# A decoder layer on one core: row pairs ahead of the K moves, all scans inside the unit loop, and the feed-forward's first batch begun in its last two units

## The chip, the cores and the metric

The kernel runs on one core of a Trainium2 chip. The metric is the device time of one execution in microseconds; lower is better. All tensors are float32 unless said otherwise.

## The reference

`x` has 4 batches of 256 rows of 256. Three blocks are added to it in turn:

```python
x = x + attention(layernorm(x), Wq, Wk, Wv, Wo)         # 32 heads of 64, 8 K/V heads, rope, causal
x = x + ssm(ctx_1024, z=layernorm(x), ...)              # selective scan over L = 1024, 256 channels, 16 states
x = x + feed_forward(layernorm(x), wq_gate, wq_up, wq_down, scales)   # 256 -> 704 -> 256, int weights
```

The scan, for each of 256 channels and 16 states, along each batch's 256 steps:

```python
state = state * exp(d_t * A) + (d_t * u_t) * B_t
y_t = sum over states of state * C_t;  y = (y + D * u) * silu(z)
```

`z` is the normalised result of the attention; the scan itself doesn't depend on it, so it can run beside the attention. The feed-forward's integer weights are dequantised as `(w - 128) * scale`.

## The kernel before, in words

Instructions are written for each engine in order, with semaphores; there is no planner. Work goes in 32 **units**, a unit being one K/V head of one batch with its four query heads (unit u is batch u // 8, head u % 8). The loop runs over u = -2 to 31 on every engine; in unit u the engines do, for that or a later unit:

- TensorE: `transpose_p(u, 0)`, `scores(u + 2)`, `transpose_p(u, 1)` and `(u, 2)`, a fill of K, V or the transposed x where `mid_fill` has one, `out_project(u - 2)`, `replicate(u)` and `values(u)`, then the fill of q for u + 4 (L1116).
- VectorE: `rope(q, u + 3)` (L754), `reciprocals(u + 1)` (L773), `negmax(u + 2)` (L765), then one item of the scan, with K's rope and `scale_attn(u)` (L872) between its steps, then the unit's other items.
- ScalarE: `copy_pt(u, 0)` (L543), the unit's first decay (L569), `copy_pt(u, 1)` and `(u, 2)`, `exps(u + 2)` for two heads (L536), `copy_rep(u)` (L550), `widen(u + 1)`, `exps` for the other two heads, the unit's other decays.
- POOL: `add_rope(q, u + 3)` (L432), then `add_y` for the items of unit u - 1 (L443, L450), then `add_rope(k, ...)` where u % 4 is 0.
- SyncE: `move_k` (L302), which spreads K over four row groups by DMA, sixteen DMAs for four units; `next_bc`, which loads the rows B and C of a pair (L309, L316).

An **item** is one of 32 vectors v (state v // 2, channel half e = v % 2) over all of L or over half of it. It takes three instructions on VectorE: `drive` (L835), the scan (L843) and `times_c` (L849); one on ScalarE, its decay; and a DMA on POOL that adds the result to y. `hc_done` counts `times_c`. An `add_y` waits for the landing of the addition before it on the same e and the same part of y; a `drive` waits for the addition that last read its part of `state`. B and C rows are in two buffers by n % 2, so pair n + 2 is loaded once pair n has been used.

In the kernel before, v = 0 to 19 are whole, one in each of units 3 to 22. Then come the first halves of v = 20 to 31, two in a unit (23 to 28), then their second halves: three, three and two in units 29 to 31, and the last four beside the feed-forward. The second halves' decays are written into `wq` and `xt_all`, which are free once all fills are done; POOL sets zeros in them first (`decay_b`, L482):

```python
if u == UNITS - 4:
    pool.wait_ge(proj_done, len(FILLS))
    ...
        nc.gpsimd.memset(z, 0.0).then_inc(decay_b, 1)
```

After the loop the feed-forward runs by batches. `gate_z(b)` (L983) multiplies y by silu(z), and waits for all additions to that half of y; TensorE transposes it, `sum_x2(b)` adds it to x1, `norm_x2`, `transpose_x2`, `copy_x2t` and `split_x2` prepare the input, then come `gate_up` (L1309), `gates`, `hidden` and `down` (L1324).

Of the kernel before, what the change touches and what calls it, by code (L numbers as in the profile page):

```python
# [45 lines left out]
WHOLE = 20  # L46
ITEMS = [(v, 0, L) for v in range(WHOLE)]
ITEMS += [(v, 0, L // 2) for v in range(WHOLE, 2 * NS)]
ITEMS += [(v, L // 2, L) for v in range(WHOLE, 2 * NS)]
FIRST_B = 2 * NS  # L50
PER_UNIT = [0] * 3 + [1] * WHOLE + [2] * 6 + [3, 3, 2]
IN_LOOP = sum(PER_UNIT)
DECAYS_B = {UNITS - 4: 3, UNITS - 3: 4, UNITS - 2: 5}
# [51 lines left out]

def region(i):


    if i < WHOLE:
        return slice(0, L)  # L110
    r = (i // 2) % 2
    return slice(r * L // 2, (r + 1) * L // 2)


def decoder_layer(nc, x, ctx_t, wqkv_t, wo_t, cos_t, sin_t, inproj_t, ssm_par, xproj_t, dtproj_t,
                  wgate_t, wup_t, wdown_t, s_gate, s_up, s_down, bc_scratch, out):
    ctx = ExitStack()
    with ctx:
# [73 lines left out]
        xt_flat = xt_all[:].rearrange("p k l -> p (k l)").rearrange("p (i n) -> p i n", n=L // 2)  # L192

        def decay_of(i):
            if i < FIRST_B:
                return decay[:, i % 2, region(i)]
            k = i - FIRST_B
            return wq_flat[:, k, :] if k < 8 else xt_flat[:, k - 8, :]
# [24 lines left out]
        y_in = [sem(f"y_in{e}") for e in range(EB)]  # L223
        y_b = [sem(f"y_b{e}") for e in range(EB)]
# [3 lines left out]
        ln_bn, ln_stat, ln_var, ln_rstd, ln_x = (sem(n) for n in ("ln_bn", "ln_stat", "ln_var", "ln_rstd", "ln_x"))  # L228
        xt_ps, xt_sb = sem("xt_ps"), sem("xt_sb")
# [27 lines left out]
        def _(sp):  # L257
# [47 lines left out]
            def load_bc(n):  # L305

                hi = L if n < WHOLE // 2 else L // 2
# [12 lines left out]
            def next_bc(i):  # L320

                if i % 2 == 0:
                    return
                sp.wait_ge(hc_done, i + 1)
                n = ITEMS[i][0] // 2 + 2
                if n < NS and i < FIRST_B:
                    load_bc(n)
                if n < NS and (i >= FIRST_B or WHOLE - 4 < i < WHOLE):
                    load_bc_b(n)
# [59 lines left out]
        def _(pool):  # L389
# [8 lines left out]
            def x_rstd(b):  # L398
# [6 lines left out]
                nc.gpsimd.tensor_tensor(r, r, half[:, b * TB:(b + 1) * TB], ALU.pow).then_inc(ln_rstd, 1)  # L405

# [29 lines left out]
            def add_y(i):  # L436

                (v, lo, hi), e = ITEMS[i], i % 2
                pool.wait_ge(hc_done, i + 1)
                if i < FIRST_B:  # L440
                    if i >= 2:
                        pool.wait_ge(y_in[e], 16 * (i // 2))
                    nc.gpsimd.dma_start(y[:, e, lo:hi], state[:, e, region(i)], accum_op=ALU.add  # L443
                                        ).then_inc(y_in[e], 16)
                else:
                    if i < FIRST_B + 2:
                        pool.wait_ge(y_in[e], 16 * (WHOLE // 2))
                    else:
                        pool.wait_ge(y_b[e], 16 * ((i - FIRST_B) // 2))
                    nc.gpsimd.dma_start(y[:, e, lo:hi], state[:, e, region(i)], accum_op=ALU.add  # L450
                                        ).then_inc(y_b[e], 16)
# [18 lines left out]

            for u in range(-2, UNITS):
# [4 lines left out]
                if u == -1:  # L476
                    x_rstd(1)
                if u == UNITS - 4:
                    pool.wait_ge(proj_done, len(FILLS))
                    for t in (wq_flat, xt_flat[:, 0:4, :]):  # L480
                        z = t.rearrange("p i (b s) -> p (i b) s", s=S)[:, :, 0:1]
                        nc.gpsimd.memset(z, 0.0).then_inc(decay_b, 1)  # L482
# [4 lines left out]
                if u == UNITS - 4:  # L487
                    x1_rstd(0, LAST, 1)
# [3 lines left out]
            def ffn_rstd(b, step):  # L492
                pool.wait_ge(st2_done, b * TB + TB)
                nc.gpsimd.tensor_tensor(rstd2[:], mv2[:, :, 1], eps[:], ALU.add).then_inc(p_chain, 1)
                pool.wait_ge(p_chain, step)
                nc.gpsimd.tensor_tensor(rstd2[:], rstd2[:], half[:, 0:TB], ALU.pow).then_inc(r2_done, 1)

            ffn_rstd(0, 2)
            add_y(IN_LOOP)
            add_y(IN_LOOP + 1)  # L500
            ffn_rstd(1, 3)
            add_y(IN_LOOP + 2)
            add_y(IN_LOOP + 3)
            x1_rstd(LAST, B, 4)
            ffn_rstd(2, 5)
            ffn_rstd(3, 6)
# [3 lines left out]
        def _(act):  # L510
# [49 lines left out]
            def decays(i):  # L560

                (v, lo, hi), e = ITEMS[i], i % 2
                if i < 2:
                    act.wait_ge(zero_done, e + 1)
                elif i < FIRST_B:
                    act.wait_ge(decay_free, i - 1)
                elif i == FIRST_B:
                    act.wait_ge(decay_b, 2)
# [45 lines left out]
            def unit(u):  # L614
# [3 lines left out]
                todo = [i for i in items(u) if i < FIRST_B]  # L618
# [10 lines left out]
                if f and f[0] == "x":  # L629
                    copy_x(f[1])  # L630
                if u >= 0:
                    copy_rep(u)
                if -1 <= u < UNITS - 1:
# [3 lines left out]
                for i in todo[1:]:  # L637
                    decays(i)
                at = FIRST_B + sum(n for w, n in DECAYS_B.items() if w < u)
                for i in range(at, at + DECAYS_B.get(u, 0)):  # L640
# [17 lines left out]
                if u == UNITS - 2:  # L658
                    act.wait_ge(r1_done, 2)
                    silu_z(0)  # L660

# [9 lines left out]
            def copy_x2t(b):  # L671
                act.wait_ge(x2t_ps, b + 1)
                nc.scalar.activation(xh2_t[:, 0, :, :], ps_r[:, 0, :].rearrange("p (k s) -> p k s", k=KT),
                                     ACT.Copy).then_inc(x2t_sb, 1)

            def gates(b):
                for i in range(HT):
# [7 lines left out]
            def ffn(b, last):  # L685
                if not last:
                    silu_z(b + 1)
                gates(b)
# [6 lines left out]
            copy_x2t(0)  # L695
            act.wait_ge(ffn_in, 16 * 8)
            ffn(0, False)
            act.wait_ge(r1_done, 4)
# [6 lines left out]
        def _(dve):  # L705
# [114 lines left out]
            def drive(i):  # L820

                (v, lo, hi), e = ITEMS[i], i % 2
                n = v // 2
                if i < FIRST_B:
                    dve.wait_ge(bc_in[n % 2], (n // 2 + 1) * 32)
                else:
                    dve.wait_ge(bc_b[n % 2], ((n - WHOLE // 2) // 2 + 1) * 32)
                dve.wait_ge(ssm_ready, 1 + 2 * (e + 1))
                if 2 <= i < WHOLE + 4:
                    dve.wait_ge(y_in[e], 16 * (min(i, WHOLE) // 2))  # L830
                elif WHOLE + 4 <= i < FIRST_B + 4:
                    dve.wait_ge(y_in[e], 16 * (i // 2 - 1))
                elif i >= FIRST_B + 4:
                    dve.wait_ge(y_b[e], 16 * ((i - FIRST_B) // 2 - 1))
# [3 lines left out]
            def scan(i):  # L838

                s_i = state[:, i % 2, region(i)]  # L840
# [4 lines left out]
            def times_c(i):  # L845

                (v, lo, hi), s_i = ITEMS[i], state[:, i % 2, region(i)]
# [67 lines left out]
            def unit(u):  # L915

                todo = items(u)
                if u + 3 < UNITS:
# [7 lines left out]
                if u + 2 < UNITS:  # L926
# [468 lines left out]
```

## Time and profile before

| what | value |
|---|---|
| median of 3 runs (lowest, highest) | 461.22 us (460.83, 461.23) |
| the profiled execution, own time | 460.07 us |
| its span, first to last instruction | 458.0 us |
| TensorE matmul busy | 401.3 us, 88% |
| VectorE busy | 350.8 us, 77% |
| ScalarE busy | 273.5 us, 60% |
| POOL busy | 114.8 us, 25% |
| mean granted TensorE clock | 0.946 |

Busy time is that of instructions; a wait is none. Instructions that issue a DMA stand in the rows of POOL and SPq with the time that the issue took. Dates are microseconds from the start of the span.

### The profile page before, as it was taken

How to read it: one execution, taken by the hardware profiler on the slowest of the kernel's cores; microseconds unless marked ns; L12 is line 12 of the kernel's file. 1: busy time of each engine (PE TensorE's matmuls, PEld its weight loads, DVE VectorE, ACT ScalarE, POOL GpSimd, SP SyncE). 2: the span in 40 equal slices, each digit the busy share in tenths (PEclk: the TensorE clock that was granted, in tenths of full speed). 3: DMA queues.
4: the chain of work that ended last, by engine and by line, in shares of the span. 5: the costliest groups of instructions: out<-in, count | busy, mean ns of one | idle time of the engine just before them, and what ended most of it. 6: DMA issues, size and time to landing. Idle time of an engine off the chain costs nothing.

```text
span 458.0 us, 8690 instructions
## 1 busy us (share of the span) xinstructions
PE 401.3 (88%) x3188; PEld 319.2 (70%) x3188; DVE 350.8 (77%) x448; ACT 273.5 (60%) x789; POOL 114.8 (25%) x122
## 2 busy tenths in 40 slices
PE   5969989799999999999999999884995765778996
PEld 3754677688888888888888888763884543556774
DVE  3785667998899999899998987828687878685431
ACT  3274996577767787776777877652666860314220
POOL 3421211151143214115322411422015223220000
PEclk9989999999999999999999999995897979597999
DMA  8858530157946865763674476373344485220000
GB/s 174 162 101 236 147 86 1 61 123 140 315 104 134 223 148 100 174 160 64 159 209 78 104 165 148 72 154 97 64 77 83 77 190 108 52 46 24 24 23 23
DMA packets 51385, 53.00 MB, mean 116 GB/s; under 512 B 29992, under 2 KB 35312, under 8 KB 51344
## 3 DMA queue, kind: packets, MB, share of 16 engines
q1 hardware_dynamic: 42976, 34.74, 29.5%
q0 software_dynamic: 6336, 16.78, 20.2%
q10 hardware_dynamic: 2032, 0.94, 0.8%
q8 instruction: 25, 0.41, 0.4%
q14 instruction: 16, 0.13, 0.1%
HBM read 26.36 MB, written 1.18 MB: 60 GB/s over the span
## 4 chain that ended last, share of the span: by engine, by line
PE 52%; issue 17%; DVE 12%; ACT 8%; POOL 5%; DMA 3%; SPq 2%; DVEq 0%; ACTq 0%; POOLq 0%
PE ps_p L1116 10%; PE ps_p L1205 7%; PE ps_s L1135 6%; PE ps_s L1309 5%; PE ps_r L1160 4%; PE ps_p L1324 4%; PE ps_r L1186 4%; ACT prob L536 3%; PE ps_p L1109 2%; PE ps_s L1139 2%; SPq L302 2%; DVE state L843 2%; DVE nmax L765 2%; PE ps_r L1171 2%; PE ps_r L1190 2%
## 5 line engine op out<-in xcount | busy, mean ns | idle before, releaser
L536 ACT ACTIVATE prob<-ps_s,nmax 128x256 f32<-128x256 f32 (+1 forms) x256 | 104.7, 431 | 31.8 <-DVE nmax L765 31.7
L432 POOL TENSOR_TENSOR rq<-tmp 128x512 f32<-128x512 f32 x32 | 41.5, 1298 | 197.8 <-DVE tmp L754 197.6
L543 ACT ACTIVATE scr<-ps_r 128x512 f32<-128x512 f32 x96 | 54.1, 596 | 50.6 <-PE ps_r L1160 50.3
L1160 PE MATMUL ps_r<-ident,prob 128*128 128x128 f32 x384 | 55.7, 281 | 18.4 <-ACT scr L543 8.4
L765 DVE TENSOR_REDUCE nmax<-ps_s 128x4 f32<-128x1024 f32 x64 | 57.9, 946 | 16.3 <-PE ps_s L1139 16.3
L1116 PE MATMUL ps_p<-xt_all,wq 128*128 128x256 f32 x256 | 64.3, 394 | 0.0
L1205 PE MATMUL ps_p<-wo,attn_t 128*128 128x256 f32 x256 | 63.6, 393 | 0.0
L1160 PEld LDWEIGHTS ps_r<-ident,prob 128*128 128x128 f32 x384 | 46.2, 145 | 24.6 <-ACT scr L543 9.4
L843 DVE TENSOR_TENSOR_SCAN state<-decay,state 128x1024 f32<-128x1024 f32 (+1 forms) x32 | 60.5, 1890 | 2.6 <-ACT decay L569 1.7
L1135 PE MATMUL ps_s<-kt,rq 32*128 32x128 f32 (+1 forms) x1024 | 53.2, 343 | 6.1 <-ACT prob L536 4.6
L536 ACT ACTIVATION_READ_ACCUMULATOR prob<-ps_s,nmax 128x1 f32 x256 | 55.4, 217 | 0.0
L1135 PEld LDWEIGHTS ps_s<-kt,rq 32*128 32x128 f32 x1024 | 45.5, 191 | 13.8 <-issue 10.9
L1116 PEld LDWEIGHTS ps_p<-xt_all,wq 128*128 128x128 f32 x256 | 46.9, 192 | 10.8 <-issue 5.2
L1205 PEld LDWEIGHTS ps_p<-wo,attn_t 128*128 128x128 f32 x256 | 49.3, 199 | 6.6 <-issue 0.2
L835 DVE TENSOR_TENSOR state<-du,bc 128x512 f32<-128x512 f32 (+1 forms) x44 | 40.7, 924 | 11.7 <-DMA bc<-bc_scratch 10.4
L849 DVE TENSOR_TENSOR state<-state,bc 128x512 f32<-128x512 f32 (+1 forms) x44 | 42.8, 974 | 0.5
L754 DVE TENSOR_TENSOR tmp<-ps_p,tab 128x1024 f32<-128x1024 f32 x32 | 38.9, 1215 | 2.9 <-PE ps_p L1116 2.7
L1186 PE MATMUL ps_r<-scr,vv 128*64 128x256 f32 x256 | 40.1, 392 | 0.0
L872 DVE TENSOR_TENSOR attn_t<-ps_r,scr 128x512 f32<-128x512 f32 x32 | 21.8, 680 | 23.0 <-PE ps_r L1190 19.3
L569 ACT ACTIVATE decay<-delta,a_neg 128x1020 f32<-128x1020 f32 (+1 forms) x32 | 31.6, 988 | 12.6 <-DVE state L843 6.4
L682 ACT ACTIVATE kt<-ps_s,sgu 128x256 f32<-128x256 f32 (+1 forms) x24 | 11.4, 473 | 32.2 <-PE ps_s L1309 31.7
L550 ACT ACTIVATE scr<-ps_r 128x512 f32<-128x512 f32 x32 | 19.4, 606 | 16.5 <-PE ps_r L1171 16.5
(118 smaller groups left out, 554.7 us busy)
## 6 DMA issues: line engine op xcount, KB each, us to landing
bc<-bc_scratch SPq DMA_DIRECT2D x20, 512.0 KB, 4.8
y<-state POOLq DMA_DIRECT2D x20, 512.0 KB, 5.5
kt<-rk SPq DMA_DIRECT2D x124, 64.0 KB, 2.0
bc<-bc_scratch SPq DMA_DIRECT2D x24, 256.0 KB, 4.4
y<-state POOLq DMA_DIRECT2D x24, 256.0 KB, 3.9
wq<-wqkv_t SPq DMA_DIRECT2D x32, 64.0 KB, 2.5
wo<-wo_t SPq DMA_DIRECT2D x2, 1024.0 KB, 7.2
xs<-x SPq DMA_DIRECT2D x4, 256.0 KB, 3.4
```

The source lines that it names most:

```text
L432: nc.gpsimd.tensor_tensor(o, tmp[:, r % 2, 0, :].rearrange("p (c s) -> p c s", c=2), tmp[:, r % 2, 1, :].rearrange("p (c s) -> p c s", c=2 ...
L536: nc.scalar.activation(prob[:, r, h, lo:hi], ps_s[:, h, lo:hi], ACT.Exp, bias=nmax[:, r, t, h:h + 1], accum_out=rsum[:, r, t, h:h + 1]).th ...
L543: nc.scalar.activation(pt[:, f, :], ps_r[:, f % 2, :], ACT.Copy).then_inc(pt_copied, 1)
L765: nc.vector.tensor_reduce(nmax[:, r, t, :], ps_s[:, :, a:z], AX.X, ALU.max, negate=True).then_inc(nmax_done, 1)
L835: nc.vector.tensor_tensor(state[:, e, region(i)], du[:, e, lo:hi], bc[:, n % 2, 0, lo:hi], ALU.mult).then_inc(drive_done, 1)
L843: nc.vector.tensor_tensor_scan(s_i, decay_of(i), s_i, 0.0, ALU.mult, ALU.add).then_inc(decay_free, 1)
L849: nc.vector.tensor_tensor(s_i, s_i, bc[:, (v // 2) % 2, 1, lo:hi], ALU.mult).then_inc(hc_done, 1)
L1116: last = nc.tensor.matmul(o, lhs, xt, start=(k == 0), stop=(k == KT - 1))
L1135: nc.tensor.matmul(ps_s[:, h, lo:lo + keys], rq[a:z, r, c, t * P:(t + 1) * P], kt[a:z, u % RING, c, 0:keys], start=(t == 1 and c == 0), st ...
L1160: last = nc.tensor.transpose(ps_r[:, f % 2, k * P:(k + 1) * P], src, ident[:])
L1186: last = nc.tensor.matmul(o[:, pair * S:(pair + 1) * S], v, pt[:, pair, odd * S:(odd + 1) * S], start=True, stop=False)
L1205: last = nc.tensor.matmul(ps_p[:, 1, t * HID:(t + 1) * HID], attn_t[:, u % 4, k, t * P:(t + 1) * P], wo[:, 2 * g + k, :], start=(g == 0 an ...
```

## The change

It has these parts:

1. SyncE: in a unit, `next_bc` for the unit before comes ahead of `load_x` and of `move_k`, and the sixteen moves are split, eight in unit u with u % 4 = 0 and eight in the next.
2. The items: first halves of v = 20 to 31 three in a unit, units 23 to 26; second halves 3, 3, 2, 2, 2 in units 27 to 31; none after the loop. The places in `state` and `decay` and the waits on y follow a list instead of the item's number. Decays of second halves are written 3, 4 and 5 in units 27, 28 and 29, the unit's first of them between `copy_pt(u, 0)` and `copy_pt(u, 1)`; eight of them are in `wq` and none in `xt_all`. The zeros stay in POOL's unit 28.
3. `negmax(0)` stands ahead of `rope(q, 1)` in unit -2.
4. Normalising x for batches 1 to 3 and dequantising the gate and up weights go from VectorE to ScalarE; POOL works out the two extra small terms.
5. The feed-forward's first batch: statistics for batch 0 in unit 26, its silu at ScalarE's end of unit 29, `gate_z(0)`, its transposes and `sum_x2(0)` in unit 30; `norm_x2(0)`, `transpose_x2(0)`, `split_x2(0)`, two tiles of gate-up, the transposes of batch 1, the other four tiles and the down-projection in unit 31.

The core of the diff:

```diff
+FIRST_HALVES = {23: 3, 24: 3, 25: 3, 26: 3}
+LAST_HALVES = {27: 3, 28: 3, 29: 2, 30: 2, 31: 2}
+DECAYS_B = {UNITS - 5: 3, UNITS - 4: 4, UNITS - 3: 5}
...
+IN_WQ = range(FIRST_B + 3, FIRST_B + 11)
...
             for u in range(UNITS):
-                if u % KG == 0 and u // KG + 1 < GROUPS:
-                    for i in range(KG):
-                        move_k(u // KG + 1, i)
+                for i in items(u - 1):
+                    next_bc(i)
                 if u in (1, 2):
                     load_x(u + 1)
-                for i in items(u - 1):
-                    next_bc(i)
+                if u % KG < 2 and u // KG + 1 < GROUPS:
+                    for i in (0, 1):
+                        move_k(u // KG + 1, u % KG * 2 + i)
...
+                for k, n in enumerate(earlier(i, tokens)):
+                    if n:
+                        pool.wait_ge(y_in[e][k], 16 * n)
...
+                elif i == IN_WQ[0]:
+                    act.wait_ge(decay_b, 1)
...
-                todo = [i for i in items(u) if i < FIRST_B]
+                at = FIRST_B + sum(n for w, n in DECAYS_B.items() if w < u)
+                todo = items(u) if u < UNITS - 5 else range(at, at + DECAYS_B.get(u, 0))
                 for i in todo[:1]:
                     decays(i)
...
+                if u in (0, KVH + 2, 2 * KVH + 2):
+                    normalise_x(u // KVH + 1)
+                if u == 11:
+                    act.wait_ge(ffn_in, 16 * 8)
+                    nc.scalar.activation(wgu[:, 0, :, :], wgu_i[:], ACT.Copy, bias=-ZERO_POINT).then_inc(wq_done, 1)
...
-                if u == UNITS - 2:
+                if u == UNITS - 3:
                     act.wait_ge(r1_done, 2)
                     silu_z(0)
...
+                if u == UNITS - 2:
+                    x1_nmr(1, LAST, 3)
+                    gate_z(0)
+                    sum_x2(0)
+                if u == UNITS - 1:
+                    gate_z(1)
...
+                if u == UNITS - 2:
+                    transpose_gz(0)
                 if u == UNITS - 1:
                     out_project(u - 1)
+                    gate_up(0, range(0, 2))
+                    transpose_gz(1)
+                    out_project(u)
+                    gate_up(0, range(2, HT))
+                    transpose_x2(1)
+                    down(0)
```

The new function that the waits on y use counts, for each kind of item (whole, first half, second half), the earlier ones of the same e that overlap:

```python
def earlier(i, span):
    e, (lo, hi) = ITEMS[i][0] % 2, span(i)
    mine = [j for j in range(i) if ITEMS[j][0] % 2 == e]
    ...
```

## Rows read from the trace of the kernel before

**Rows 1.** Busy time by stretches: start:end, length, busy per engine, granted clock, DMA

```profile
93.00:250.00 157.00, 156.65 (x1414) 130.79 (x1413) 144.62 (x155) 116.17 (x357) 48.04 (x40) 1.00 0.64 151
313.00:325.00 12.00, 9.37 (x32) 7.43 (x34) 8.69 (x12) 4.05 (x13) 2.97 (x3) 0.56 0.47 88
```

**Rows 2.** TensorE in order of time: start, length, line, instruction, idle before it

```profile
29.01 1.97 PE L1135 MATMUL ps_s<-kt,rq 32*128 32x256 f32 x32 [3.54 <-ACT prob L536]
...
373.12 1.11 PE L1160 MATMUL ps_r<-ident,prob 128*128 128x128 f32 x4 [4.25 <-ACT scr L543]
...
409.01 1.05 PE L1309 MATMUL ps_s<-kt,wgu 128*128 128x256 f16 x8
...
428.47 1.05 PE L1309 MATMUL ps_s<-kt,wgu 128*128 128x256 f16 x8
...
442.10 5.53 PE L1309 MATMUL ps_s<-kt,wgu 128*128 128x256 f16 x48
```

**Rows 3.** VectorE in order of time, the first instruction of units 24 to 29 among them

```profile
23.20 1.81 DVE L765 TENSOR_REDUCE nmax<-ps_s 128x4 f32<-128x1024 f32 x2
...
286.98 1.22 DVE L754 TENSOR_TENSOR tmp<-ps_p,tab 128x1024 f32<-128x1024 f32 x1
...
297.75 1.22 DVE L754 TENSOR_TENSOR tmp<-ps_p,tab 128x1024 f32<-128x1024 f32 x1
...
310.69 0.69 DVE L835 TENSOR_TENSOR state<-du,bc 128x512 f32<-128x512 f32 x1 [9.93 <-DMA bc<-bc_scratch]
...
316.32 1.22 DVE L754 TENSOR_TENSOR tmp<-ps_p,tab 128x1024 f32<-128x1024 f32 x1
...
330.05 1.22 DVE L754 TENSOR_TENSOR tmp<-ps_p,tab 128x1024 f32<-128x1024 f32 x1
...
340.02 2.06 DVE L902 BATCH_NORM_STATS2 stats<-x 128x6 f32<-128x256 f32 x6
...
342.53 1.19 DVE L754 TENSOR_TENSOR tmp<-ps_p,tab 128x1024 f32<-128x1024 f32 x1
...
352.47 0.19 DVE L773 RECIPROCAL rinv<-rsum 128x8 f32<-128x8 f32 x1
353.98 1.82 DVE L765 TENSOR_REDUCE nmax<-ps_s 128x4 f32<-128x1024 f32 x2 [1.31 <-PE ps_s L1139]
...
379.93 0.69 DVE L872 TENSOR_TENSOR attn_t<-ps_r,scr 128x512 f32<-128x512 f32 x1 [3.60 <-PE ps_r L1190]
```

**Rows 4.** SyncE's queue in order of time: the sixteen moves of unit 24

```profile
293.95 11.27 SPq L302 DMA_DIRECT2D kt<-rk  x16
```

**Rows 5.** Groups of VectorE by line and form: busy, mean ns, idle before

```profile
L835 DVE TENSOR_TENSOR state<-du,bc 128x512 f32<-128x512 f32 x24 | 16.4, 682 | 11.7 <-DMA bc<-bc_scratch 10.4 <-DMA y<-state 1.3
L843 DVE TENSOR_TENSOR_SCAN state<-decay,state 128x512 f32<-128x512 f32 x12 | 14.7, 1224 | 2.1 <-ACT decay L569 1.7
L849 DVE TENSOR_TENSOR state<-state,bc 128x512 f32<-128x512 f32 x24 | 16.5, 688 | 0.5
```

**Rows 6.** ScalarE in order of time, units 28 to 30

```profile
338.38 0.77 ACT L569 ACTIVATE decay<-delta,a_neg 128x510 f32<-128x510 f32 x1
...
360.02 2.58 ACT L569 ACTIVATE wq<-delta,a_neg 128x510 f32<-128x510 f32 x4
...
370.20 1.28 ACT L668 ACT_TABLE_LOAD   x1
371.49 1.09 ACT L668 ACTIVATE kt<-x,nmr,rstd 128x256 f32<-128x256 f32 x2
```

**Rows 7.** POOL in order of time, units 24 and 28

```profile
291.81 2.11 POOL L432 TENSOR_TENSOR rk<-tmp 128x512 f32<-128x512 f32 x1 [0.55 <-DVE tmp L756]
...
345.02 1.76 POOL L443 DMA_DIRECT2D y<-state  x2
346.14 0.77 POOL L482 MEMSET wq<- 128x16 f32 x1
```

**Rows 8.** Additions to y issued from 270 to 360 us, issue to landing

```profile
DMA to landing us min/median/max: 3.3/4.3/6.9
```

More of the change, by code:

```diff
@@ L44, with scan_items @@
 NPAR = DC + 3 + NS
[L46 to L53, printed above, removed]
+SPLIT = 20
+SPLIT_N = (SPLIT + 1) // 2
+FIRST_HALVES = {23: 3, 24: 3, 25: 3, 26: 3}
+LAST_HALVES = {27: 3, 28: 3, 29: 2, 30: 2, 31: 2}
+DECAYS_B = {UNITS - 5: 3, UNITS - 4: 4, UNITS - 3: 5}
+def scan_items():
+    order = [(v, 0, L) for v in range(SPLIT)]
+    per = [int(3 <= u < 3 + SPLIT) for u in range(UNITS)]
+    for part, table in ((0, FIRST_HALVES), (1, LAST_HALVES)):
+        v = SPLIT
+        for u, n in table.items():
+            for _ in range(n):
+                order.append((v, part * L // 2, (part + 1) * L // 2))
+                v += 1
+            per[u] = n
+    return order, per
+ITEMS, PER_UNIT = scan_items()
+FIRST_B = ITEMS.index((SPLIT, L // 2, L))
+IN_WQ = range(FIRST_B + 3, FIRST_B + 11)
 def mid_fill(u):
@@ L103, in items, with kind, place, j_of @@
     return range(at, at + PER_UNIT[u])
-def region(i):
[L109 to L112, printed above, removed]
+def kind(i):
+    v, lo, hi = ITEMS[i]
+    return 0 if hi - lo == L else 1 if lo == 0 else 2
+def place(i):
+    v, lo, hi = ITEMS[i]
+    if v < SPLIT:
+        return lo, hi
+    r = ((v - SPLIT) // 2 + kind(i)) % 2
+    return r * L // 2, (r + 1) * L // 2
+def region(i):
+    lo, hi = place(i)
+    return slice(lo, hi)
+def earlier(i, span):
+    e, (lo, hi) = ITEMS[i][0] % 2, span(i)
+    mine = [j for j in range(i) if ITEMS[j][0] % 2 == e]
+    counts = []
+    for k in range(3):
+        met = [n for n, j in enumerate([j for j in mine if kind(j) == k]) if span(j_of(mine, k, n))[0] < hi
+               and span(j_of(mine, k, n))[1] > lo]
+        counts.append(met[-1] + 1 if met else 0)
+    return counts
+def j_of(mine, k, n):
+    return [j for j in mine if kind(j) == k][n]
+def tokens(i):
+    return ITEMS[i][1:]
 def decoder_layer(nc, x, ctx_t, wqkv_t, wo_t, cos_t, sin_t, inproj_t, ssm_par, xproj_t, dtproj_t,
@@ L560, in decays @@
             def decays(i):
-                (v, lo, hi), e = ITEMS[i], i % 2
-                if i < 2:
+                (v, lo, hi), e = ITEMS[i], ITEMS[i][0] % 2
+                if i not in IN_WQ:
                     act.wait_ge(zero_done, e + 1)
[L565 to L568, printed above, removed]
+                    met = [j for j in range(i) if ITEMS[j][0] % 2 == e and place(j)[0] < place(i)[1]
+                           and place(j)[1] > place(i)[0] and j not in IN_WQ]
+                    if met:
+                        act.wait_ge(decay_free, met[-1] + 1)
+                elif i == IN_WQ[0]:
+                    act.wait_ge(decay_b, 1)
                 nc.scalar.activation(
@@ L630, in unit @@
                     copy_x(f[1])
+                if u == UNITS - 1:
+                    copy_x2t(0)
                 if u >= 0:
                     copy_rep(u)
+                if u == UNITS - 1:
+                    act.wait_ge(r1_done, 4)
+                    silu_z(1)
+                    gates(0, range(2))
                 if -1 <= u < UNITS - 1:
@@ L917, in unit @@
                 todo = items(u)
+                if u == UNITS - 1:
+                    norm_x2(0)
+                if u == -2:
+                    negmax(0)
                 if u + 3 < UNITS:
@@ L1030, in ffn @@
             def ffn(b, last):
-                if not last:
+                if not last and b:
                     gate_z(b + 1)
                 for i in range(HT):
-                    hidden(b, i)
-                    if i == 0 and not last:
+                    if b or i > 1:
+                        hidden(b, i)
+                    if i == (1 if b == 0 else 0) and not last:
                         sum_x2(b + 1)
@@ L1041, in ffn @@
                 if b == 0:
-                    item(IN_LOOP + 2)
-                    item(IN_LOOP + 3)
                     x1_stats(LAST, B)
-                    x1_nmr(LAST, B, 3)
+                    x1_nmr(LAST, B, 5)
                 result(b)
-            sum_x2(0)
-            item(IN_LOOP)
-            norm_x2(0)
+            for u in range(-2, UNITS):
+                unit(u)
+            for i in range(2):
+                hidden(0, i)
             add_attention(LAST)
-            split_x2(0)
-            item(IN_LOOP + 1)
             ffn(0, False)
```

189 lines of the change are left out of this document (85 added, 104 removed).

## The prediction

> **What bounds the kernel now.** I read the busy time by stretches first. From 93 to 250 us TensorE is busy 156.65 of 157 us at granted clock 1.00, that is 2.4 GHz [rows 1]: there only TensorE's work counts, and what the change takes from or gives to another engine is hidden. So I looked for the places where TensorE is not full, engine by engine in order of time, and took the start of VectorE's instructions for a unit as its date. They are four.
>
> The start: TensorE idles 3.54 us ahead of the scores of unit 1 (29.01), behind ScalarE's exponentials of unit 0 [rows 2], which wait for `negmax(0)`; that stands at 23.20 behind the rope of q1 [rows 3].
>
> Unit 25: SyncE issues sixteen K moves, 11.27 us, before it gets to the rows B and C of the next pair [rows 4]. `drive` waits 9.93 us for them and starts at 310.69 [rows 3]. TensorE stops twice, and from 313 to 325 is granted only 0.56, most of it the lower level, 1.2 GHz [rows 1].
>
> Units 27 to 31: VectorE's 12.5, 9.9 and 12.7 us for units 27, 28 and 29 [rows 3] are above the 9.8 us that 157 us of full TensorE give for each of some 16 units. VectorE and ScalarE set the pace.
>
> The feed-forward: from the first gate-up of batch 1 (409.01) to that of batch 2 is 19.5 us, and from there to batch 3's 13.6 us [rows 2]. Batch 1 is longer because gating batch 2 waits for the last scans' additions to y.
>
> The profiled execution took 460.07 us, span 458.0, and the median is 461.22. I reckon on the span's dates and add the difference, 3.2 us.
>
> **The start: a gain of 2.4.** `negmax(0)` goes ahead of the rope of q1. It can start when the scores are there, 1.22 to 2.9 us sooner; the rope's 1.22 us (as at 297.75) is the lower bound, the wait for q1's fill in front of it the rest. I take 2.8. Scores 1 then start some 2.7 us sooner, near 26.4, if K's move for unit 1 has landed by then, and the 3.54 us of idle shrink to under 1. Rows at the lower clock follow that idle time now, so another 0.7 comes with it: 3.4. From it goes what `normalise_x(1)` costs ScalarE in unit 0, where it is full: two activations, 1.09 us by the two of `silu_z` at 371.49 [rows 6], less 0.15. I take 2.4, bounds 1.2 and 3.4. Identity is not in the trace; Copy and Abs run there between exponentials with no load. The Trainium skill, page ScalarE: Activation LUTs, section Table sets: the hidden batching unit, says that identity is in every set, so by it no load is added; no run here shows it yet. A load each way would cost 2 x 1.28.
>
> **ScalarE instead of VectorE: 0.** Dequantising in units 11 and 14 and normalising in 10 and 18 lie where TensorE is full [rows 1]. By the activations of [rows 6] they are 1.1 to 1.5 us each, 1.1 for 512 elements in two and, as an estimate, 1.5 for 1,408 in one; ScalarE is busy 116 of those 157 us, which hides them. Without that cover it would be 5 us.
>
> **SyncE's order.** The rows of the pair after next no longer stand behind sixteen moves, but behind eight. For units 4 to 22 it is hidden. Unit 25 is costed below.
>
> **Three halves in a unit.** A half costs VectorE 0.68 + 1.22 + 0.69 = 2.6 us [rows 5], and it is on the path from unit 23, as the units that have no other wait are VectorE's. Dates, before any gain at the start:
>
> Unit 24 starts at 286.98 + 2.6 = 289.6. Unit 25 at 289.6 + 10.8 + 2.6 = 303.0 (297.75 before) [rows 3].
>
> Unit 25 has a new wait. POOL adds unit 23's three halves to y in unit 24, and the third is on the same half of y and the same e as the first: it waits for the first one's landing. Behind it on POOL stands the rope of K, behind that SyncE's moves, behind them the load of row pair 13, which the first half of unit 25 needs. POOL: rope of q, then the first addition 2.5 us into the unit (345.02 against 342.53), landing 4.3 later (3.3 to 6.9) [rows 7, 8], the third, and K's rope 2.1 [rows 7]: 299.3. Eight moves, half of 11.27: 304.9. The row pair took 5.4 us to land from SyncE's last move (293.95 + 11.27 to 310.69): 310.3. `drive` could start 3.0 us into the unit, 306.0. So 9.9 us of wait become 4.3, not 0; bounds 0 and 7. From landing to the next unit 5.6 + 2.6: unit 26 starts at 318.5 (316.32).
>
> Unit 26: 13.7 + 2.6 + 0.85 for the statistics of batch 0 (a third of 2.06 plus the aggregations), with TensorE slow again after its idle time: 335.7. Unit 27: 12.5 + 2.6 - 2.5 (the statistics, moved away): 348.3 (342.53) [rows 3, 5].
>
> **Unit 28: a second new wait, 6.8 us.** ScalarE comes to a unit's first decay some 4 us before VectorE starts the unit (338.38 against 342.53) [rows 6, 3]. The decays in wq wait for POOL's zeros (`decay_b`). Before, they stood at the end of unit 28 and POOL wrote the zeros at 346.14, 3.6 us into it [rows 7]: no wait. Now the first of them, item 35, stands between `copy_pt(28, 0)` and `copy_pt(28, 1)`, and the zeros behind three additions, the third with the same wait for a landing: 2.5 + 4.3 + 1.1 = 8 us into unit 28. What is queued behind it on ScalarE are the copies of the transposed probabilities, so replicate and values on TensorE, and `scale_attn(28)` on VectorE. Decay 0.65, copies 1.1, 2.5 from replicate to scaling (at a lower clock, after 10 us idle): scaling at 12.3 us into the unit where it would be at 5.5. The unit takes 19.3 instead of 12.5: unit 29 at 367.6 (352.47). Bounds: 0 if the zeros were early, 9.4 by a landing of 6.9.
>
> **Units 29 to 31.** Unit 29: 12.65, less one half, less its waits for a slow TensorE (1.31 [rows 3], and as much again), plus 1.7 of statistics: 9.4, so unit 30 at 377.0. The gate of batch 0 comes one unit sooner: four decays 2.58, the table load 1.28, two silus 1.09 [rows 6] now stand ahead of `copy_pt(30, 0)` as they stood ahead of head 31's. Exponentials of 31 end 6.2 us into unit 29 (7.55 less 1.31), copy at 11.8: 379.4. From the transposes that wait for it to scaling took 6.8 us (373.12 to 379.93, lower clock) [rows 2, 3]: 386.2. The Trainium skill, same page, section What ACT_TABLE_LOAD costs, has about 2.66 us for a switch with its drain; the row shows 1.28 and the silu 1.29 after the load's start. By the page 1.4 us more.
>
> Before, from that scaling (of head 31) to the end of the first down-projection were 29.1 us (379.93 to 409.01) [rows 3, 2]. Now the same chain starts at head 30's scaling and has in it one more out-projection, replicate and values (1.7 + 1.6); a half scan goes in as one leaves: 32.4. So 418.6, 9.6 later than before.
>
> **The feed-forward: a gain of 5.8.** All additions to y are issued before gate-up of batch 0 is over, so gating batch 2 finds them landed: 13.6 in place of 19.5 [rows 2]. What covers them is 20 us of work; without it the 5.8 are lost.
>
> **Sum**: +9.6 - 5.8 - 2.4 = +1.4 on the span. Half scans that wait on additions two units back, and TensorE getting back to 2.4 GHz sooner than in [rows 2], pull either way; I take 0.7 off for the shorter idle time ahead of unit 26. 461.22 + 0.7 = 461.9.
>
> **Rivals.** One, both new waits as costed: 461.9, chance 0.4, own range 459 to 464.5; the issue order of three queues speaks for it. Two, the row pair is in time (POOL's third addition does not hold K's rope, or SyncE is faster): 4.3 us and the slow stretch in unit 26 go, 455. That is the faster side, chance 0.2; against it, the third addition's wait is in the code. Three, the zeros are in time, ScalarE is not held: 6.8 less, 455, chance 0.15. It needs POOL 12 us sooner. Four, slower: additions land after 6.9 us rather than 4.3, as one does now beside loads: 2.6 more in front of both waits, 467, chance 0.15; it decides from about 5 us. Five, the start gives nothing, as K's move for unit 1 lands late: 464, chance 0.1.
>
> A measurement of this kernel tells about 0.2% from no change, that is 460.3 to 462.1. Of rival one a quarter is below, a quarter within; of two and three nearly all is below: faster 0.38, same 0.17, slower 0.45. The range reaches to two and three and almost to four: 454.5 to 466.5.
>
> **What would show it.** `exps(0)` start near 22.2. A wait of VectorE for `bc` in unit 25 of 2 to 7 us, with POOL's K rope 9 us or more into unit 24. A wait of ScalarE on `memset wq` of some 12 us in unit 28: without it, rival three. VectorE waiting 6 us for head 30's values. Gate-up of batch 1 to that of batch 2 at 13.6. Wrong it would be above all by a wait that the third half makes on y or `bc` in a unit where I have none, or by a clock that stays low for longer.

## The result: 1% slower, and the profile after

The changed kernel took 465.74 us (median of 19 runs, 463.56 to 471.93), the kernel before 461.36 (19 runs, 459.65 to 464.2). The ratio is 1.0086, 95% interval 1.0064 to 1.0109: slower, by about 4 us on 461. Ratios leave disturbed runs out, so here and in the second and the ninth experiment they differ a little from the quotient of the medians. The profiled execution took 468.31 us, span 466.5, 2.6 us above the median; its start is late, as the stretches will show.

The first view is the busy time by stretches of the changed kernel, with columns as in [rows 1]: from the start to the copying of the scale factors (`replicate`) for unit 0, from that of unit 23 to that of unit 31, and from there to the end.

```profile
0.00:50.38 50.38, 40.42 (x214) 27.07 (x215) 29.71 (x37) 22.74 (x62) 13.91 (x27) 0.90 0.76 170
283.74:403.29 119.55, 83.08 (x601) 66.20 (x600) 85.92 (x125) 61.38 (x179) 31.64 (x35) 0.81 0.46 97
403.29:466.50 63.21, 55.46 (x349) 42.12 (x347) 29.97 (x67) 16.81 (x34) 5.32 (x10) 1.00 0.12 29
```

The same stretches of the kernel before:

```profile
0.00:47.45 47.45, 36.60 (x214) 24.72 (x215) 28.95 (x37) 22.52 (x62) 13.08 (x25) 0.96 0.75 163
279.68:377.44 97.76, 75.61 (x594) 60.75 (x593) 72.33 (x103) 61.16 (x178) 25.79 (x28) 0.86 0.50 103
377.44:458.00 80.56, 62.94 (x357) 46.31 (x355) 43.73 (x87) 17.30 (x35) 11.06 (x16) 0.88 0.20 44
```

Compare each line with its partner. At the end VectorE lost 13.8 us of work (43.73 to 29.97) and the stretch lost 17.4. Units 24 to 31 gained the same work (72.33 to 85.92), and became 21.8 us longer, with the granted clock down from 0.86 to 0.81. The start is 2.9 longer, at clock 0.90 in place of 0.96, though it should have become 2.4 shorter. By unit 4 the lag is 4 us (its `replicate` at 97.35, before at 93.30).

VectorE in order of time, columns as in [rows 3]; the L825 lines open units 23 to 28, and unit 29 opens with L844, as at 352.47 there:

```profile
278.83 1.23 DVE L825 TENSOR_TENSOR tmp<-ps_p,tab 128x1024 f32<-128x1024 f32 x1
...
293.71 1.22 DVE L825 TENSOR_TENSOR tmp<-ps_p,tab 128x1024 f32<-128x1024 f32 x1
...
298.80 1.23 DVE L827 SCALAR_TENSOR_TENSOR tmp<-ps_p,tab 128x1024 f32<-128x1024 f32 x1 [1.48 <-PE ps_p L1174]
...
303.35 0.69 DVE L940 TENSOR_TENSOR attn_t<-ps_r,scr 128x512 f32<-128x512 f32 x1 [2.20 <-PE ps_r L1248]
...
309.78 1.22 DVE L825 TENSOR_TENSOR tmp<-ps_p,tab 128x1024 f32<-128x1024 f32 x1
...
312.71 0.68 DVE L903 TENSOR_TENSOR state<-du,bc 128x512 f32<-128x512 f32 x1
...
322.56 1.22 DVE L825 TENSOR_TENSOR tmp<-ps_p,tab 128x1024 f32<-128x1024 f32 x1
...
338.55 1.19 DVE L825 TENSOR_TENSOR tmp<-ps_p,tab 128x1024 f32<-128x1024 f32 x1
...
346.02 0.69 DVE L903 TENSOR_TENSOR state<-du,bc 128x512 f32<-128x512 f32 x1 [4.48 <-DMA y<-state]
...
354.24 1.22 DVE L825 TENSOR_TENSOR tmp<-ps_p,tab 128x1024 f32<-128x1024 f32 x1
...
362.56 1.22 DVE L911 TENSOR_TENSOR_SCAN state<-wq,state 128x512 f32<-128x512 f32 x1 [4.71 <-ACT wq L621]
...
367.46 0.69 DVE L940 TENSOR_TENSOR attn_t<-ps_r,scr 128x512 f32<-128x512 f32 x1 [3.68 <-PE ps_r L1248]
...
373.92 0.19 DVE L844 RECIPROCAL rinv<-rsum 128x8 f32<-128x8 f32 x1
```

The differences of the dates are the lengths of the units:

| unit | predicted | measured |
|---|---|---|
| 23 | 14.8 | 14.9 |
| 24 | 13.4 | 16.1 |
| 25 | 15.5 | 12.8 |
| 26 | 17.2 | 16.0 |
| 27 | 12.6 | 15.7 |
| 28 | 19.3 | 19.7 |
| 29 | 9.4 | 9.7 |

At 312.71 there is no wait for the rows, where [rows 3] has 9.93 us. At 346.02 there is one that the prediction doesn't have. Unit 28 has the predicted wait. ScalarE shows it from its side (first line; the other three are the last decay ahead of the gate of batch 0 and the gate, as in [rows 6]):

```profile
361.74 0.72 ACT L621 ACTIVATE wq<-delta,a_neg 128x510 f32<-128x510 f32 x1 [14.13 <-POOL wq L542]
...
381.85 0.75 ACT L621 ACTIVATE decay<-delta,a_neg 128x510 f32<-128x510 f32 x1
382.62 1.28 ACT L740 ACT_TABLE_LOAD   x1
383.92 1.09 ACT L740 ACTIVATE kt<-x,nmr,rstd 128x256 f32<-128x256 f32 x2
```

POOL in units 24 and 28, which answers to [rows 7]. The second DMA line in each is the third addition, which waits for the landing of the first:

```profile
296.23 1.76 POOL L503 DMA_DIRECT2D y<-state  x2
300.06 0.86 POOL L503 DMA_DIRECT2D y<-state  x1 [2.08 <-DMA y<-state]
300.62 1.60 POOL L492 TENSOR_TENSOR rk<-tmp 128x512 f32<-128x512 f32 x1
...
356.75 1.80 POOL L503 DMA_DIRECT2D y<-state  x2
360.70 0.87 POOL L503 DMA_DIRECT2D y<-state  x1 [2.15 <-DMA y<-state]
361.25 0.46 POOL L542 MEMSET wq<- 128x16 f32 x1
```

SyncE's queue from unit 24 on ([rows 4] before):

```profile
302.25 4.95 SPq L355 DMA_DIRECT2D kt<-rk  x8
307.24 3.44 SPq L362 DMA_DIRECT2D bc<-bc_scratch  x4
```

TensorE, columns as in [rows 2]: unit 24, unit 28, and the first gate-ups of batches 1, 2 and 3:

```profile
294.98 3.78 PE L1174 MATMUL ps_p<-xt_all,wk 128*128 128x256 f32 x8 [3.90 <-DVE tmp L825]
...
363.57 1.09 PE L1229 MATMUL ps_r<-ident,scr 128*128 128x128 f32 x4 [10.09 <-ACT scr L593]
...
423.34 1.05 PE L1379 MATMUL ps_s<-kt,wgu 128*128 128x256 f16 x8
...
436.96 1.05 PE L1379 MATMUL ps_s<-kt,wgu 128*128 128x256 f16 x8
...
450.59 5.53 PE L1379 MATMUL ps_s<-kt,wgu 128*128 128x256 f16 x48
```

From unit 23 to the gate-up of batch 1 are 144.5 us (278.83 to 423.34); the forecast was 143.8. From there to batch 2 are 13.6, where [rows 2] has 19.5.

### The profile page after: what moved, and what is told of

It reads as the page before. It is cut to its first block, busy times and chain, and to the rows that moved or that the text cites. A ratio compares the mean times of both kernels' runs of the same rounds, so it can differ in the third digit from the quotient of the medians.

```text
span 466.5 us, 8757 instructions
## 1 busy us (share of the span) xinstructions
PE 406.5 (87%) x3188; PEld 323.7 (69%) x3188; DVE 348.1 (75%) x441; ACT 278.4 (60%) x797; POOL 116.5 (25%) x129
## 3 DMA queue, kind: packets, MB, share of 16 engines
q0 software_dynamic: 6336, 16.78, 19.7%
## 4 chain that ended last, share of the span: by engine, by line
PE 49%; issue 24%; DVE 11%; POOL 6%; DMA 5%; ACT 4%; DVEq 0%; POOLq 0%; ACTq 0%
PE ps_p L1174 9%; PE ps_p L1263 7%; PE ps_p L1394 5%; PE ps_s L1193 5%; PE ps_r L1218 4%; PE ps_r L1244 4%; DMA y<-state 4%; PE ps_s L1379 3%; PE ps_r L1229 2%; PE ps_r L1248 2%; POOL y L503 2%; PE ps_s L1197 2%; DVE state L911 2%; POOL rq L492 2%; PE ps_p L1167 1%
## 5 line engine op out<-in xcount | busy, mean ns | idle before, releaser
L593 ACT ACTIVATE scr<-ps_r 128x512 f32<-128x512 f32 x96 | 54.3, 597 | 54.5 <-PE ps_r L1218 54.2
L1218 PE MATMUL ps_r<-ident,prob 128*128 128x128 f32 x384 | 57.2, 288 | 12.7 <-ACT scr L593 6.6
L1174 PE MATMUL ps_p<-xt_all,wq 128*128 128x256 f32 x256 | 65.5, 400 | 1.8 <-DVE tmp L825 1.8
L911 DVE TENSOR_TENSOR_SCAN state<-decay,state 128x1024 f32<-128x1024 f32 (+1 forms) x36 | 65.3, 1815 | 1.1
L1218 PEld LDWEIGHTS ps_r<-ident,prob 128*128 128x128 f32 x384 | 48.1, 150 | 19.0 <-ACT scr L593 7.5
L1193 PE MATMUL ps_s<-kt,rq 32*128 32x256 f32 (+1 forms) x1024 | 55.5, 353 | 4.8 <-ACT prob L586 3.7
L1193 PEld LDWEIGHTS ps_s<-kt,rq 32*128 32x128 f32 x1024 | 47.4, 197 | 13.0 <-issue 8.8
L503 POOL DMA_DIRECT2D y<-state x44 | 38.8, 920 | 35.9 <-DVE state L917 23.8
L940 DVE TENSOR_TENSOR attn_t<-ps_r,scr 128x512 f32<-128x512 f32 x32 | 21.8, 680 | 30.7 <-PE ps_r L1248 29.8
L1244 PE MATMUL ps_r<-scr,vv 128*64 128x256 f32 x256 | 41.8, 406 | 0.0
L825 DVE TENSOR_TENSOR tmp<-ps_p,tab 128x1024 f32<-128x1024 f32 x32 | 38.9, 1215 | 2.0 <-PE ps_p L1174 1.6
L621 ACT ACTIVATE decay<-delta,a_neg 128x1020 f32<-128x1020 f32 (+1 forms) x36 | 34.1, 968 | 6.5 <-DVE decay L888 6.1
```

The lines of the kernel that those rows point to most:

```text
L593: nc.scalar.activation(pt[:, f, :], ps_r[:, f % 2, :], ACT.Copy).then_inc(pt_copied, 1)
L911: nc.vector.tensor_tensor_scan(s_i, decay_of(i), s_i, 0.0, ALU.mult, ALU.add).then_inc(decay_free, 1)
L1174: last = nc.tensor.matmul(o, lhs, xt, start=(k == 0), stop=(k == KT - 1))
L1193: nc.tensor.matmul(ps_s[:, h, lo:lo + keys], rq[a:z, r, c, t * P:(t + 1) * P], kt[a:z, u % RING, c, 0:keys], start=(t == 1 and c == 0), st ...
L1218: last = nc.tensor.transpose(ps_r[:, f % 2, k * P:(k + 1) * P], src, ident[:])
L1244: last = nc.tensor.matmul(o[:, pair * S:(pair + 1) * S], v, pt[:, pair, odd * S:(odd + 1) * S], start=True, stop=False)
```

## The experiments

Below, "the change" is the changed kernel, and each ratio is to the kernel before, from five rounds. The change was taken as five parts: one, SyncE's order; two, three halves in a unit; three, `negmax(0)` ahead of the rope; four, ScalarE in VectorE's place; five, the last second halves and the first feed-forward batch inside the loop.

**1. The first second half's decay out of wq.** It then needs no zeros from POOL, and the zeros are needed one item later.

```diff
-IN_WQ = range(FIRST_B + 3, FIRST_B + 11)
+IN_WQ = range(FIRST_B + 4, FIRST_B + 11)
```

> The changed kernel with one edit: item 35's decay goes to its place in the decay buffer, and the range in wq begins one item later, so ScalarE meets the wait for POOL's zeros at the end of unit 28 instead of between two copies. Theory one (the wait of 14.1 us holds the copies of the transposed probabilities, and unit 28 grows from some 12.6 to 19.7 us): ScalarE's wait goes, unit 28 falls to 12.5 to 14 us, and the time falls by 5 to 7 us, to 459 to 461, under the kernel before or level with it. Rival (unit 28 is long because of three halves and additions that land late, ScalarE's wait is only beside them): under 2 us.

459.76 us, ratio 0.9934 (0.9903 to 0.9965), about 7 us off the change's 1.0086. ScalarE has no wait for POOL any more. VectorE, unit 27's drive, then the first instructions of units 28 and 29:

```profile
343.82 0.69 DVE L903 TENSOR_TENSOR state<-du,bc 128x512 f32<-128x512 f32 x1 [4.45 <-DMA y<-state]
...
352.05 1.22 DVE L825 TENSOR_TENSOR tmp<-ps_p,tab 128x1024 f32<-128x1024 f32 x1
...
364.89 0.20 DVE L844 RECIPROCAL rinv<-rsum 128x8 f32<-128x8 f32 x1
```

Unit 28 takes 12.8 us instead of 19.7: 6.8 less, what the prediction charged for this wait. Unit 27's wait is untouched.

**2. The halves of `state` taken in turn.** A half scan uses half r of its state buffer; the change picks r by a rule that shifts by one between first and second halves. So v = 20's second half gets the place that v = 30's first half used two items before.

```diff
-    r = ((v - SPLIT) // 2 + kind(i)) % 2
+    r = ((v - SPLIT) // 2 + 1) % 2
```

> The changed kernel with one edit: an item's half of state and decay is ((v - 20) // 2 + 1) % 2 for first and second halves alike. In the changed kernel the first second half (v = 20) gets the region of v = 30, two items back on the same e, whose addition to y starts only in unit 27. Theory: the 4.48 us that VectorE waits on an addition in unit 27 go, and the time falls by 3 to 4.5 us, to 461 to 463. Rival (unit 28's wait is set by POOL, which waits for landings, and takes it back): the wait goes and the time falls by under 1 us.

465.68 us, ratio 1.0013 (0.9973 to 1.0053). By the ratio this is 3.4 us less than the change, with intervals that just miss each other (1.0053 and 1.0064); by the median it is 0.1 less. So the times don't tell the theory from its rival. In the trace unit 27's wait is gone: the unit takes 12.5 us (341.18 to 353.70) in place of 15.7, and unit 28 still takes 19.4.

**3. The start's part undone.**

```diff
-                if u == -2:
-                    negmax(0)
...
-                if 0 < u + 2 < UNITS:
+                if u + 2 < UNITS:
```

> The changed kernel with negmax(0) back behind the rope of q1. In the changed kernel's trace the scores of unit 1 start 2.4 us sooner, but units 0 to 4 end 4 us later, with TensorE at the lower level from 30.5 to 34 and from 41.8 to 48 us. Theory one (the earlier start only thins TensorE's work and the clock takes more than it gave): 2 to 3 us faster than the changed kernel, 463, and replicate of unit 4 at about 94.5 us in place of 97.4. Rival (the clock falls there for another reason, the gain of 2.4 is real): 2 us slower, 468.

467.63 us (466.01 to 469.8), ratio 1.0122 (1.0086 to 1.0159): 1.7 to 1.9 us more than the change by ratio and by median, with intervals that overlap. So that the clock takes all of the gain back isn't what happened, and a gain near 2 is the likelier reading, not a shown one. Unit 4's `replicate` is at 98.07 here and at 97.35 in the change.

**4. SyncE's order alone, in the kernel before.**

```diff
-                if u % KG == 0 and u // KG + 1 < GROUPS:
-                    for i in range(KG):
-                        move_k(u // KG + 1, i)
-                if u in (1, 2):
-                    load_x(u + 1)
...
+                if u in (1, 2):
+                    load_x(u + 1)
+                if u % KG < 2 and u // KG + 1 < GROUPS:
+                    for i in (0, 1):
+                        move_k(u // KG + 1, u % KG * 2 + i)
```

> The kernel before with part 1 of the change alone: SyncE loads the rows of the units behind it ahead of the K moves, eight moves in each of two units. With two halves in a unit no third addition holds K's rope. Theory: the wait of 9.93 us in unit 25 goes, with the slow stretch of TensorE behind it, so 9 to 12 us faster than the kernel before, 449 to 452. Rival (VectorE or TensorE takes it back in units 26 to 28, or the moves of unit 25 come too late for the scores): 0 to 5 us.

451.62 us, ratio 0.9777 (0.9744 to 0.9811): 10.3 us faster than before. VectorE, the first instruction of unit 25, its drive, and the first of unit 26:

```profile
298.74 1.22 DVE L754 TENSOR_TENSOR tmp<-ps_p,tab 128x1024 f32<-128x1024 f32 x1
...
301.67 0.68 DVE L835 TENSOR_TENSOR state<-du,bc 128x512 f32<-128x512 f32 x1
...
308.70 1.22 DVE L754 TENSOR_TENSOR tmp<-ps_p,tab 128x1024 f32<-128x1024 f32 x1
```

The 9.93 us wait is gone: unit 25 takes 10.0 us where it took 18.6, and unit 26 takes 11.0 where it took 13.7. So this part was worth 10 us, and the others together cost some 14.

**5. Both waits mended in the change** (the edits of 1 and 2 together).

> The changed kernel with both edits, item 35's decay outside wq and the halves of state and decay alternating. Theory: with ScalarE's wait gone, POOL no longer sets unit 28, so the 4.45 us of VectorE's wait in unit 27 now count: 3 to 4.5 us under the first experiment's 459.8, 455.5 to 457. Rival (another wait, for TensorE or a row, takes their place): 459 to 460.

455.0 us, ratio 0.9871 (0.9822 to 0.9919), about 10 us less than the change. VectorE: unit 27's first instruction, its drive, and the first instructions of units 28 and 29:

```profile
334.12 1.19 DVE L825 TENSOR_TENSOR tmp<-ps_p,tab 128x1024 f32<-128x1024 f32 x1
...
337.03 0.68 DVE L903 TENSOR_TENSOR state<-du,bc 128x512 f32<-128x512 f32 x1
...
346.64 1.22 DVE L825 TENSOR_TENSOR tmp<-ps_p,tab 128x1024 f32<-128x1024 f32 x1
...
359.49 0.19 DVE L844 RECIPROCAL rinv<-rsum 128x8 f32<-128x8 f32 x1
```

Unit 27 takes 12.5 us (the forecast 12.6), unit 28 12.9.

**6. SyncE's order and `negmax(0)` alone, in the kernel before** (the edit of 4, and the reverse of 3).

> The kernel before with parts 1 and 3: the rows ahead of the K moves, and negmax(0) ahead of the rope of q1. The third experiment took part 3 back and cost about 2 us. Theory (the same gain stands alone): 449 to 450.5. Rival (in the kernel before the clock takes it back, as the changed kernel's slow stretch from 41 to 48 us hints): 451 to 454.

449.43 us, ratio 0.9761 (0.972 to 0.9803), and once more, as experiment 10:

> The sixth kernel once more, beside the ninth, as what the ninth would have to beat: 449 to 450.

450.14 us, ratio 0.9777 (0.9741 to 0.9812). By the medians `negmax(0)` adds 1.5 to 2.2 us to experiment 4, by the ratios 0 to 0.7: its own gain isn't settled here. These kernels and that of experiment 4 beat the change and the kernel before. The stretches of experiment 6, then those of experiment 5 (start to unit 0; unit 23 to unit 31; the rest):

```profile
0.00:46.29 46.29, 36.09 (x214) 24.38 (x215) 29.70 (x37) 22.52 (x62) 13.55 (x25) 0.96 0.77 166
278.53:365.52 86.99, 71.59 (x594) 58.06 (x592) 72.26 (x103) 60.87 (x178) 25.79 (x28) 0.93 0.52 115
365.52:446.60 81.08, 63.43 (x357) 46.60 (x355) 43.70 (x87) 17.30 (x35) 11.04 (x16) 0.88 0.20 44
```

```profile
0.00:44.92 44.92, 34.92 (x214) 23.24 (x215) 29.70 (x37) 22.50 (x62) 13.89 (x27) 1.00 0.77 163
279.42:388.65 109.23, 81.25 (x602) 65.54 (x601) 85.94 (x125) 61.54 (x179) 31.15 (x35) 0.84 0.51 107
388.65:451.90 63.25, 55.45 (x349) 42.13 (x347) 29.96 (x67) 16.76 (x34) 5.31 (x10) 1.00 0.12 29
```

The two kernels differ by parts two, four and five, with the two waits mended. 13.7 us of VectorE's work leave the last stretch, which gets 17.8 shorter, for a stretch that gets 22.2 longer, at clock 0.84 in place of 0.93: a loss of 4.4 us behind unit 23, read from one profile of each. That part four has no share in it isn't tested; its work lies ahead of unit 23.

**7. SyncE's order undone in the change.**

> The changed kernel with part 1 undone: sixteen moves in one go and ahead of the rows. Theory (part 1 is what keeps the rows in time with three halves too): the moves end 5 us later, the rows of pair 13 land near 317.5 on the changed kernel's dates, 5 us after VectorE wants them, and TensorE goes slow behind it: 470 to 475. Rival (the additions' waits cover the rows): within 1 us of the changed kernel.

476.9 us, ratio 1.0341 (1.0304 to 1.0378): 11.8 more than the change by the ratios. SyncE's queue and VectorE's drive in unit 25:

```profile
299.11 10.03 SPq L355 DMA_DIRECT2D kt<-rk  x16
```

```profile
314.32 0.69 DVE L903 TENSOR_TENSOR state<-du,bc 128x512 f32<-128x512 f32 x1 [13.22 <-DMA bc<-bc_scratch]
```

The wait is 13.2 us, not the 5 that were expected. The time is above the 470 to 475 expected. Part one is worth 12 us with the other parts and 10 without.

**8. Normalising on VectorE again, in the kernel of experiment 5.** POOL's two steps that prepare the factors for ScalarE go too.

```diff
-                if u in (0, KVH + 2, 2 * KVH + 2):
-                    normalise_x(u // KVH + 1)
...
+                if u in (0, KVH + 2, 2 * KVH + 2):
+                    x_norm(u // KVH + 1)
```

> The fifth kernel with the normalisation of batches 1 to 3 back on VectorE and POOL's two extra terms left out; dequantising stays on ScalarE. Theory (ScalarE is full in unit 0, and the 1.09 us there are on the path): 0.5 to 1.5 us under the fifth. Rival (VectorE in units 0 to 4 sets the pace through softplus): equal or up to 1 us slower.

454.49 us, ratio 0.9853 (0.9818 to 0.9887), not to be told from experiment 5. From the `replicate` of unit 0 to that of unit 1 are 9.4 us, and 10.4 in experiment 5 and in the change.

**9. The thirds in other units, in the kernel of experiment 5.**

```diff
-FIRST_HALVES = {23: 3, 24: 3, 25: 3, 26: 3}
-LAST_HALVES = {27: 3, 28: 3, 29: 2, 30: 2, 31: 2}
+FIRST_HALVES = {23: 3, 24: 2, 25: 3, 26: 2, 27: 2}
+LAST_HALVES = {28: 3, 29: 3, 30: 3, 31: 3}
-DECAYS_B = {UNITS - 5: 3, UNITS - 4: 4, UNITS - 3: 5}
+DECAYS_B = {UNITS - 4: 6, UNITS - 3: 6}
```

> The fifth kernel with other counts of halves: first halves 3, 2, 3, 2, 2 in units 23 to 27, second halves 3 in each of units 28 to 31, decays 6 and 6 in units 28 and 29. Units 24 and 26, where TensorE waits 3.8 and 2.0 us for VectorE's rope with a fill of K or V behind it and then runs at the lower level, get two halves. Theory (the third half costs more than its 2.6 us there, through TensorE's clock): units 23 to 27 together lose some 7 us where VectorE's work moved is 5.2, and the whole ends 1 to 2 us under the fifth's 455. Rival (units 30 and 31 stand on the chain to the feed-forward, so each half moved there costs 2.6 us or more in full): 0 to 4 us slower than the fifth.

458.04 us, ratio 0.9832 (0.9788 to 0.9876). By the ratio it is like experiment 5, by the median 3 more: inconclusive as a time. The edit took a half out of unit 24 and left three in unit 23, which is what puts off unit 24's rope and the fill behind it, so it didn't remove the cause it was meant to. Its trace shows that cause by itself. TensorE's fill of K, and VectorE's first instructions of units 24 and 25:

```profile
298.64 3.78 PE L1174 MATMUL ps_p<-xt_all,wk 128*128 128x256 f32 x8 [3.76 <-DVE tmp L825]
```

```profile
297.37 1.22 DVE L825 TENSOR_TENSOR tmp<-ps_p,tab 128x1024 f32<-128x1024 f32 x1
...
310.84 1.22 DVE L825 TENSOR_TENSOR tmp<-ps_p,tab 128x1024 f32<-128x1024 f32 x1
```

Unit 24 takes 13.5 us with two halves, where experiment 6 takes 10.8 with two (286.16 to 296.93). The start of this execution was late (unit 0's `replicate` at 52.42), but from unit 4 to unit 23 it takes 186.4 us, as long as before.

## Why the prediction was right on the sum, and which of its steps failed

**The sum.** 461.9 us was forecast and 465.7 measured. That is inside the stated range by 0.8 us, and outside rival one's own range of 459 to 464.5. Of the forecast waits one came and one didn't, and a third came that wasn't forecast, so that the sum is near is in good part luck.

**Held.** Unit 28's new wait was the largest term, 6.8 us for 12 us of ScalarE's waiting; the trace has 14.1 of waiting and the first experiment 6.8 us of time. Within it the zeros were ready 7.5 us into the unit and not 8, and the scaling came at 13.2 and not 12.3. TensorE stands for 10.1 us meanwhile. The wait for head 30's values is 6.0 us, as said. Units 23 and 29 came within 0.3 us. The feed-forward's 13.6 came to the digit.

**The gate and the normalising.** At 382.62 the table load takes 1.28 us. It starts as the decay before it ends (381.85 + 0.75), and the next activation starts 1.30 after the load's start, so the 1.4 us more that a drain would cost aren't there. The Trainium skill, page ScalarE: Activation LUTs, section What ACT_TABLE_LOAD costs, has about 2.66 us with the drain; here the measurement decides. The normalising on ScalarE brings no load: the traces of both kernels have seven table loads. The Trainium skill, same page, section Table sets: the hidden batching unit, has it of identity, and the trace agrees.

**Failed: the wait for row pair 13 in unit 25, 4.3 us, measured 0.** Its chain was right in kind: the third addition did wait for a landing, with K's rope behind it. Its sizes were off. K's rope ended 8.5 us into unit 24 (300.62 + 1.60 against 293.71) where the working has 9.7, and eight moves took 4.95 us, not 5.6. So the load was issued 13.5 us into the unit, not 15.3: 1.8 us sooner. And unit 24 was itself 2.7 longer. Together that is 4.5 us, a little more than the 4.3 of the wait; the load issued at 307.24 had 5.5 us before it was needed at 312.71, and loads of rows landed there 3.4 to 5.2 us after their issue.

**Mis-sized: the third half in units 23 and 24, 2.6 us each.** I priced a half as VectorE's own 2.6 us, with TensorE in time. But unit 24 opens with the rope that TensorE's fill of K waits for, and unit 23's third half puts that off. TensorE waits 3.9 us (before, it waited 1.2), runs the fill at the lower clock, 3.78 us instead of 1.99, and VectorE waits 1.5 and 2.2 us for what follows. Experiments 5 and 6 show it without the change's other waits. TensorE's fill of K in 5, then in 6:

```profile
290.55 3.78 PE L1174 MATMUL ps_p<-xt_all,wk 128*128 128x256 f32 x8 [3.78 <-DVE tmp L825]
```

```profile
287.43 1.99 PE L1118 MATMUL ps_p<-xt_all,wk 128*128 128x256 f32 x8 [1.55 <-DVE tmp L754]
```

Units 23 to 26 take 59.6 us in experiment 5 and 44.3 in 6. Less the 0.85 us of statistics that the prediction moves into unit 26, that is 14.4 us for four more halves: 3.6 us each instead of 2.6, 4.0 us over the four, most of the 4.4 us lost between these two kernels. Of it 2.6 us are unit 24's and 1.5 unit 26's. Experiment 9 shows unit 24's share by itself: with two halves in the unit, but three in unit 23, the fill is as slow and the unit 2.7 us longer. Unit 26's share isn't the same everywhere: the unit takes 16.0 us in experiment 5 and 14.6 in experiment 8. The prediction named only that a clock could stay low, and gave it no price.

**Failed: unit 27, 12.6 us, measured 15.7.** The prediction gave the unit its busy time and a third half, and no wait on an addition; it overlooked the step from first to second halves, where the rule that picks the half of `state` shifts by one. The drive of v = 20's second half waits 4.48 us for the addition of v = 30's first half, which is issued only in unit 27. Experiment 1 has the same wait (4.45 us), and in 2 and 5 it is gone and the unit takes 12.5. "Wrong it would be above all by a wait that the third half makes on y or `bc` in a unit where I have none" names its kind, not its place.

**Undecided: the start, -2.4 us.** In the change's profile unit 0's replicate is 2.9 us later than before, in experiment 5's 2.5 earlier. The first stretch ran at 0.90 in the one and 1.00 in the other, with the same instructions in it. `exps(0)` starts at 22.68 in the change, where the prediction has 22.2, and the scores of unit 1 at 26.65, where it has 26.4, so the step itself took place. Medians give it about 2 us (experiment 3). By unit 4 only 0.3 us of the 2.5 in experiment 5 were left (93.03 against 93.30). From unit 0 to unit 4 experiment 5 takes 48.1 us and before 45.9. Of these 2.2 us the normalising is 0.6: it adds 1.0 in unit 0, as forecast, and with it back on VectorE (experiment 8) the four units take 47.5. The other 1.6 need not be the change's: experiments 6 and 10 are one and the same kernel, and take 45.9 and 47.5. From unit 4 to unit 23 nothing changed: 186.4 us before and in experiments 5 and 6, so ScalarE's added work costs 0 there, as forecast. What sets the clock of the start from run to run wasn't found.

**The rivals.** Rival two was right about the row pair but not about the 455 us. Unit 25 gave back 2.7 us and not 4.3, with a wait of 0.97 us for an addition in it (at 317.39) that wasn't forecast; unit 24 took 2.7, and unit 27's wait 3.1. Rival three's price was right (experiment 1), its condition was not met. Additions landed after 3.8 us in the middle from 290 to 360 us, so rival four's 6.9 wasn't there. The sum came near because of misses on both sides: +2.7 (unit 24), -2.7 (25), -1.2 (26), +3.1 (27), +0.4 (28) and +0.3 (29), then -1.2 for head 30's scaling (8.0, not 9.2) and -0.7 from there to the gate-up of batch 1 (31.7, not 32.4). That makes +0.7. Of the difference between 461.9 and 465.7 this leaves 3.1: the 0.7 taken off at the end of the sum, and 2.4 for what lies ahead of unit 23, if these lengths hold for the median execution too. That is the whole gain forecast for the start.

## What to carry to other kernels

In a queue that issues DMAs, put the load that the next step waits for ahead of a batch of moves: that one reordering is 10 of 461 us here, and all the rest of the change lost 14. Put nothing that waits on another engine's late step between copies on the path of the slowest engine: 14 us of ScalarE's waiting on 0.46 us of zeros cost 6.8. An item more in a unit can cost more than its own busy time, 3.6 us for 2.6 here, if it delays what the matrix engine waits for first, and a buffer rule that alternates must be followed over the place where the kind of item changes.

## What the runs showed of the hardware

- TensorE ran the same K fill at 3.78 us (granted clock 0.50, 1.2 GHz) after 3.90, 3.78 and 3.76 us of idle time in unit 24, and at 1.99 us (1.00, 2.4 GHz) after 1.55.
- One and the same instruction order from the start to unit 0's `replicate` took 50.4 us at granted clock 0.90 in one execution (the change) and 44.9 at 1.00 in another (experiment 5).
- One and the same kernel took 13.8 us from unit 3's `replicate` to unit 4's in one execution (experiment 6, clock 1.00 from 75 to 90 us) and 15.5 in another (experiment 10, clock 0.93).
- Additions of 256 KB from SBUF to SBUF landed 3.3 to 6.0 us after their issue (median 3.8, from 290 to 360 us of the change), and SyncE took 4.95 us to issue eight moves of 64 KB in unit 24 and 6.51 in unit 25.
